# First columns of each later scan worked out by GpSimd from the step sizes on, and 16 spare bf16 products on TensorE before a chain

**Profile.** One profiled execution on the slowest core, in us unless ns is written; L12 is line 12 of the kernel. 1 busy time (PEld: TensorE's weight loads), 2 busy tenths in 40 slices (PEclk: granted clock), 3 DMA queues, 4 the chain that ended last, 5 costly groups with the idle time before them and its releaser, 6 DMA issues. The chain is left out here.

```text
span 2020.5 us, 37363 instructions
## 1 busy us (share of the span) xinstructions
PE 1693.5 (84%) x13074; PEld 1085.7 (54%) x13103; DVE 1461.6 (72%) x4098; ACT 947.0 (47%) x3204; POOL 362.8 (18%) x301
## 2 busy tenths in 40 slices
PE   6998899979998888695665988997888998966995
PEld 2333466636663444363333655664666666655884
DVE  5888799779977997445895787786576677731776
ACT  3553366436643553122774565663555555612230
POOL 0553056305530554000000000000000000002111
PEclk8999999999998999755786899987899999967998
DMA  5343133213321221201920000000011111004330
GB/s 218 102 126 106 45 99 108 68 55 97 108 66 35 54 64 33 73 3 51 222 88 0 1 1 1 1 1 1 21 42 64 42 42 43 1 10 138 102 115 9
DMA packets 79370, 124.28 MB, mean 62 GB/s; under 512 B 17806, under 2 KB 49935, under 8 KB 75600
## 3 DMA queue, kind: packets, MB, share of 16 engines
q1 hardware_dynamic: 77360, 117.68, 20.1%
q0 software_dynamic: 1824, 4.21, 0.6%
HBM read 89.31 MB, written 31.24 MB: 60 GB/s over the span
## 5 line engine op out<-in xcount | busy, mean ns | idle before, releaser
L1792 POOL TENSOR_TENSOR scan_out<-scan_out,bc 128x512 f32<-128x512 f32 x256 | 324.8, 1269 | 467.8 <-DVE gs L1263 368.3
L1308 DVE TENSOR_TENSOR_SCAN scan_out<-gbank,dbx 128x512 f32<-128x512 f32 x256 | 313.2, 1223 | 18.6 <-ACT dbx L767 1.3
L1930 PE MATMUL ybank<-scan_out,ident 128*128 128x512 f32 x512 | 293.3, 655 | 32.1 <-POOL scan_out L1792 31.6
L1891 PE MATMUL cbank<-gs,a_part 128*128 128x8 f16 x5120 | 173.1, 167 | 24.4 <-DVE gs L1295 22.2
L1267 DVE TENSOR_TENSOR dbx<-um,bc 128x504 f32<-128x504 f32 x256 | 171.1, 668 | 11.4 <-ACT dbx L767 11.3
L763 ACT ACTIVATE gbank<-ee,a_coef 128x504 f32<-128x504 f32 x256 | 173.5, 678 | 8.2 <-DVE scan_out L1308 2.4
L1811 POOL DMA_INDIRECT xs_dram<-x_row,pos_u x16 | 15.7, 979 | 864.5 <-DVEq L1729 859.9
L1891 PEld LDWEIGHTS cbank<-gs,a_part 128*128 128x128 bf16 x5120 | 151.6, 98 | 31.6 <-DVE gs L1295 23.0
L797 ACT ACTIVATE s_cur<-cbank 128x16 f32<-128x16 f32 x256 | 47.1, 184 | 231.1 <-PE cbank L1891 231.1
L1930 PEld LDWEIGHTS ybank<-scan_out,ident 128*128 128x128 f32 x512 | 78.5, 192 | 113.8 <-POOL scan_out L1792 99.3
L1884 PEld LDWEIGHTS cbank<-pparts,identb 128*128 128x128 bf16 x768 | 53.2, 103 | 145.9 <-ACT v_stage L781 76.8
(11 more groups left out here) (288 smaller groups left out, 3468.8 us busy)
## 6 DMA issues: line engine op xcount, KB each, us to landing
bc<-bcd SPq DMA_DIRECT2D x64, 512.0 KB, 5.0
w<-in_w SPq DMA_DIRECT2D x11, 1024.0 KB, 5.0
xs_dram<-no_row SPq DMA_DIRECT2D x1, 8995.0 KB, 58.8
kT_dram<-x_row SPq DMA_DIRECT2D x32, 256.0 KB, 5.4
v_dram<-v_stage SPq DMA_DIRECT2D x32, 256.0 KB, 4.8
x_kT<-kT_dram SPq DMA_DIRECT2D x8, 1024.0 KB, 4.9
x_v<-v_dram SPq DMA_DIRECT2D x8, 1024.0 KB, 4.9
v_ctx<-in_ctxT SPq DMA_DIRECT2D x32, 128.0 KB, 4.9
```

Of the source, the lines that this page charges most:

```text
L1308: dve.tensor_tensor_scan(hh[:, u % 2].rearrange("p b t -> p (b t)"), gbank[u % 2][:, :], dbx[:, u % 2].rearrange("p b t -> p (b t)"), 0.0, ...
L1792: pool.tensor_tensor(hc[:, u % 2, :], hh[:, u % 2].rearrange("p b t -> p (b t)"), bc[:, u // 4, 1, :], ALU.mult).then_inc(hc_ready, 1)
L1891: ins = pe.matmul(cbank[u % 2][:, m * B:(m + 1) * B], a_parts[a][:, k, m * P:(m + 1) * P], gs2[:, g, k * B:(k + 1) * B], start=False, stop ...
L1930: pe.matmul(ybank[u % 4][:, :], ident[:, :], hc[:, u % 2, :], start=False, stop=True, skip_group_check=True).then_inc(hc_used, 1)
```

**Starting point.**

| what | us |
|---|---|
| median of 3 executions | 2023.75 (2021.84 to 2024.46) |
| the profiled execution, its own time | 2022.32 |
| its span in the profile | 2020.5 |
| TensorE busy | 1693.5 (84%) |
| VectorE busy | 1461.6 (72%) |
| ScalarE busy | 947.0 (47%) |
| GpSimd busy | 362.8 (18%) |
| mean granted TensorE clock | 0.895 of full |

**Task.**

```python
def _selective_scan(xp, delta, A, Bm, Cm):      # d_inner 512, d_state 16
    def step(h, inp):
        x_t, dt_t, B_t, C_t = inp
        A_bar = 1.0 + A[None] * dt_t[..., None]
        B_bar = B_t[:, None, :] * dt_t[..., None]
        h = A_bar * h + B_bar * x_t[..., None]
        y_t = jnp.sum(C_t[:, None, :] * h, axis=-1)
        return (h, y_t)
...
def step(carry, xs):                            # the gated recurrence
    r, state = carry
    qt, kt, vt = xs
    r = decay * r + kt * vt
    retained = (qt * r).reshape(B, D)
    inp = retained @ Wi.T + bi
    gate = jax.nn.sigmoid(inp @ Wg.T + bg)
    blended = gate * state + (1.0 - gate) * inp
    state = jnp.tanh(blended @ A.T + inp @ Bm.T)
    return ((r, state), state @ Wo.T + bo)
...
x = _layernorm(x + selective_scan_block(x))
x = _layernorm(x + gated_recurrence(x, ctx, ctx))
... # ternary FFN, attention, cross attention, routed FFN
```

**Change tried.**

`entries` of rounds 1 to 3 moves from VectorE to GpSimd, where it is issued as soon as the step sizes are ready and the last states are saved; its fused add-and-multiply becomes two operations, so it has five there. Round 0 keeps its `entries` on VectorE. On TensorE, before each of the rounds 1 to 4, 16 bf16 products of 448 columns, into columns of a bank that nothing reads, are run between the last product of the stretch and the wait for `p_ready`.

```diff
                 if s < NCH:
-                    entries()
+                    if s == 0:
+                        entries()
                     dve.wait_ge(bc_loaded[0], 16 * ((NS // 2) * s + 1))
...
         @block.gpsimd
         def _(pool):
+            def entries():
+                shape = [P, NS, ND, B]
+                at_0 = lambda ap: ap[:, :, :].rearrange("p d (b t) -> p d b t", b=B)[:, :, :, 0:1].rearrange("p d b o -> p (o d) b")\
+                    .rearrange("p (o d) b -> p o d b", o=1).broadcast_to(shape)
...
+                pool.wait_ge(dt_ready, s + 1)
+                pool.wait_ge(head_loaded, 16 * (s + 1))
+                pool.wait_ge(h_saved, 64 * s + 2)
+                pool.wait_ge(h_in, 64 * s)
+                pool.tensor_tensor(e4, at_0(ee), coef, ALU.mult).then_inc(entry_steps, 1)
+                pool.tensor_tensor(p4, at_0(um), heads_b, ALU.mult).then_inc(entry_steps, 1)
+                for n in range(2):
+                    pool.wait_ge(entry_steps, 4 * (s - 1) + 1 + 2 * n)
+                    if n == 0:
+                        pool.tensor_scalar(entry[:, :, :], entry[:, :, :], 1.0, None, ALU.add).then_inc(entry_steps, 1)
+                    else:
+                        pool.tensor_tensor(e4, e4, h4, ALU.mult).then_inc(entry_steps, 1)
+                pool.wait_ge(entry_steps, 4 * s)
+                pool.tensor_tensor(e4, e4, p4, ALU.add).then_inc(entry_ready, 1)
+
             for s in range(NCH):
+                if s:
+                    entries()
...
             for s in range(NCH + 1):
                 if s:
+                    pe.wait_ge(pf_ready, KD * s)
+                    for _ in range(16):
+                        pe.matmul(cbank[0][:, 64:512], identb[:, :], a_parts[0][:, :, :].rearrange("p k n -> p (k n)")[:, 64:512],
+                                  start=True, stop=True, skip_group_check=True)
                     pe.wait_ge(p_ready, s)
```

More of the change, by code:

```diff
@@ L349, in build_program @@
         entry_ready = sem("entry_ready")
+        entry_steps = sem("entry_steps")
         gsf_done = sem("gsf_done")
@@ L1780, in _ @@
         def _(pool):
+            def entries():
+                shape = [P, NS, ND, B]
+                at_0 = lambda ap: ap[:, :, :].rearrange("p d (b t) -> p d b t", b=B)[:, :, :, 0:1].rearrange("p d b o -> p (o d) b")\
+                    .rearrange("p (o d) b -> p o d b", o=1).broadcast_to(shape)
+                by_n = lambda ap: ap.rearrange("p (n d) b -> p n d b", d=ND)
+                e4, h4 = by_n(entry[:, :, :]), by_n(hstate[:, :, :])
+                p4 = hh[:, 0].rearrange("p b t -> p (b t)").rearrange("p (n d b) -> p n d b", n=NS, d=ND)
+                coef = a_coef[:, :].rearrange("p (n d o) -> p n d o", d=ND, o=1).broadcast_to(shape)
+                heads_b = b_head[:, :, :].rearrange("p n (o b) -> p n o b", o=1).broadcast_to(shape)
+                pool.wait_ge(dt_ready, s + 1)
[12 more added lines that the diff above has]
+                pool.tensor_tensor(e4, e4, p4, ALU.add).then_inc(entry_ready, 1)
             for s in range(NCH):
+                if s:
+                    entries()
                 def contract(j, u, last):
```

**After the run.** The edit hardly moved the run time (+0.3%).

The changed kernel takes 2029.55 us (median of 7 executions, 2029.14 to 2029.88) against 2023.75 us: 5.8 us more, ratio 1.003 with a 95% interval of 1.0018 to 1.0041.

The account below looks back on a forecast made before the run. It took the stretch between rounds, where nothing overlaps, to bound the kernel. Earlier chain starts (3.6 us) and TensorE's clock (5 us) summed to 8.6 us saved, giving 2015 us, 8 times in 10 within 2008 to 2023.

Parts of the forecast that it names:

- 3.6 us from earlier starts of the chain: Chain starts before rounds 2 and 3 come 1.8 us earlier before round 3, round 2 alike; round 1 gains nothing.
- 5 us from TensorE's clock: With TensorE busy until the chain begins, rounds 1 to 3 lose less to a low clock: 5 us together.
- The change takes 3.85 us off VectorE.: Before round 3, VectorE's time from starting `entries` to the chain's first product, 649.50 to 653.35, goes away: 3.85 us.
- The first columns come in time or nearly.: GpSimd's five operations take 7 to 8 us with hand-overs, starting some 8 us before VectorE is free.
- The spare products then set the start.: On TensorE, 16 products take 3.1 us, ending about 651.5 before round 3 and 244.9 before round 1.
- Half of the clock's loss comes back, 5 us.: Round 1's opening loses 3.6 us to a clock of 0.69; half returns in each of three rounds, 5 us.
- The way to the other side.: Before three rounds GpSimd takes some 13 us, columns come 1 to 2 us late: 2028 us; chance of slower 0.13.

**Why the prediction was wrong.**

It forecast 2015 us, faster by 8.6 us; the kernel became 5.8 us slower. Of its two terms, 3.6 us from earlier starts of the chain became 4.5 us of later starts, and 5 us from TensorE's clock became 0.1.

**The main cause.** GpSimd's five operations, run beside VectorE, made VectorE's share of the serial stretch before each of rounds 1 to 3 about 5 us longer, more than the 3.6 us, up to the first `gated` (VectorE's product that starts the chain), that VectorE was spared. Before round 2 the scalings and normalisations grew from 1.11 + 1.38 to 3.66 + 3.60 us, and the time from the step sizes to the parts of the chain's input from 7.88 to 13.07 us. Net, the chains started 1.33, 1.58 and 1.55 us later, 4.5 us of the 6.9 between the two profiles (5.8 between the medians). Shown both ways: with the same GpSimd work into spare tiles and the first columns still made on VectorE, the kernel took 2037.93 us against 2023.87, and its chains started about 5 us later three times; with GpSimd's part alone (no spare products) it took 2027.35; with GpSimd held back until VectorE's parts were ready, VectorE's operations had their old lengths (that kernel took 2036.55 us against 2024.32, because the first scan, which waits for the columns, then started 3.9 us later in each round). The Trainium skill, page "SBUF — State Buffer", section "Who interferes with whom", states that VectorE and GpSimd share one pair of ports as an exclusive lock, taken by VectorE's copies and scalings in the modes that use both ports and by its operations with two inputs in SBUF, and that whichever starts second blocks until the first is done. For GpSimd's two-input operations the traces agree: a 128x16 product of 0.17 us took 1.35 us beside a GpSimd operation of 1.35. For its one-input addition they agree only in part (last section).

**"The change takes 3.85 us off VectorE."** This step failed. It kept the operations that stay on VectorE at their lengths of before, so what GpSimd's company does to them was put at nothing. The wait of 3.85 us did go, but 4.96, 5.19 and 5.15 us came back in those operations before rounds 1, 2 and 3.

**"The first columns come in time or nearly."** Right: before round 2 they were ready at 447.64 us, 5.2 us before VectorE's parts. GpSimd took 7.7 us for the estimated 7 to 8.

**"The spare products then set the start."** Wrong before rounds 2 and 3, where they ended at 448.05 and 651.92 us and VectorE's parts came at 452.84 and 656.69. Their size was right: 3.19 us for an estimated 3.1. With the spare products alone the stretches kept their lengths to 0.05 us. In both kernels VectorE, not TensorE, is what the start waited for.

**"Half of the clock's loss comes back, 5 us."** It did not. Around the three starts the granted clock stood at 0.50 for 6.8, 6.8 and 13.7 us, where it had been 10.2 each before; round 1 opened (247 to 260 us of the span) at a mean of 0.74 instead of 0.69. But from first `gated` to last scan round 1 took 139.66 us for 139.79, round 2 138.28 for 139.06, and round 3 139.17 for 138.39: 0.1 us together. TensorE was left idle for 4.9 us behind the spare products before rounds 2 and 3. Elsewhere the slow clock moved: in the projections ahead of round 2 it was 0.83 over 20 us where it had been 1.00, and from the last scan to the step sizes took 54.83 us for 52.14; ahead of round 3 it went the other way, 52.30 for 54.83. Such shifts of 2.5 us cancel here; they were seen, not steered. In the profiles of all seven kernels (these two and five variants) the time from last scan to step sizes was either 52.1 to 52.3 us, at a mean granted clock of 0.97 to 1.00, or 54.8, at 0.91 to 0.94.

**The way to the other side.** It named GpSimd slowed beside VectorE's fast copies, to some 13 us, with 2028 us for the kernel: the right encounter, but the wrong loser. GpSimd took 7.7 us and its columns were in time; the loss was VectorE's, on the path. That 2028 lies near the measured 2029.55 is luck.

**What stays open.** With the spare products alone the kernel took 2026.54 us against 2023.87, ratio 1.0012 (1.0003 to 1.0022), without a longer stretch. Of the 6.9 us between the profiles before and after, 2.05 lie between the last scan and the start of the last chain. Some 1 us of this is a later issue of that chain's weight loads, seen in both profiles with spare products: from its input to its start the last chain waited 11.58 and 11.38 us there, and 10.20 to 10.64 in the five profiles without. Why, and the rest, was not settled. With the spare products alone the projections ahead of rounds 2 and 3 both took 54.8 us, and before only the second did; the difference, 2.7 us, is the size of that kernel's loss, but one profile each does not show a cause.

**What to carry to other kernels.**

Before moving work from VectorE to an idle GpSimd, list what VectorE does meanwhile: if those operations lie on the path and are fast copies, scalings or two-input operations in SBUF, count what GpSimd's company may add to them against what VectorE is spared; GpSimd's whole time there is a cautious estimate. Here 7.7 us of GpSimd's work cost VectorE 5.2 us, against 3.6 us saved. An engine that stands idle needs its releaser read first: keeping TensorE busy until VectorE is ready starts nothing sooner.

**What the runs showed of the hardware.**

- A small VectorE operation can be held for the whole of a GpSimd operation with two inputs: 128x16 took 1.35 us instead of 0.17 beside one of 1.35, and 128x504 took 1.97 instead of 0.68.
- Not every overlap is such a hold. GpSimd's one-input addition was recorded with 1.85 to 1.94 us, but the first VectorE operation to start beside it lost only about 0.4 us (128x4 took 0.57 instead of 0.16, 128x16 0.57 instead of 0.17, a cast 0.84 instead of 0.42), and operations with two inputs that started later beside it lost nothing. Why is open; GpSimd's records are rough. Before round 1 of the kernel after:

```profile
237.62 1.86 POOL L1803 TENSOR_SCALAR entry<-entry 128x512 f32<-128x512 f32 x1
...
238.91 0.69 DVE L1417 TENSOR_TENSOR pf<-pf,pparts 128x512 f32<-128x512 f32 x1
```

- They take turns, and GpSimd waits too: its second operation took 1.90 us beside two one-input scalings that took 1.11 us together without GpSimd, and 2.32 us beside the two-input form of the same, where the mean of a GpSimd operation of that size in the rounds is 1.27 us.
- Rewriting one-input operations as two-input ones, to leave their fast form, was no way out: the two scalings took 4.53 us instead of 3.66 beside GpSimd.
- Behind VectorE's parts, where only four VectorE operations ran beside it, GpSimd still needed 450.28 to 457.67, 7.4 us, for what VectorE did in 3.4 us (443.88 to 447.27).
